# A vision tower on one core: two attention stages without loops, and another way to the maxima and the normalisation in its quantised MLP

## The diff under test

The loops over pairs in the first stage (on ScalarE, VectorE and TensorE; GpSimd keeps its own) and in the second attention (on all four engines) become straight sequences of the same steps. A maximum over partitions is no longer GpSimd's all-reduce: TensorE multiplies the column of maxima, broadcast to 128 columns, with the identity, so that each partition of the result holds all 128 values, and VectorE reduces that row. This is done twice for the weights, in steps 1 and 2 of the first stage, and twice in the MLP. In the down phase of the MLP VectorE adds epsilon and computes the shift, GpSimd takes the power, and ScalarE applies the normalisation, three tiles behind the tile it lowers. The small tiles for mean, root and shift are doubled there.

```diff
         step(t, t % 2, n // 2 - 1)
+def in_turn(step, n):
+    for t in range(n):
+        step(t, t % 2, t // 2)
...
         ps_qkT = ps_p[:, 0:3, :].rearrange("p a b -> p (a b)")
-        ps_o = ps("ps_o", [P, HEADS0 * VW])
+        ps_o = ps("ps_o", [P, HEADS0 * VW + P])
...
-                in_pairs(act, body, N)
+                in_turn(body, N)
                 for t in range(N, N + 3):
...
                             if t == 3:
-                                pool.wait_ge(wmax_ready, 2)
-                                nc.gpsimd.partition_all_reduce(wall[:, :], wmax[:, :], P,
-                                                               bass.bass_isa.ReduceOp.max
-                                                               ).then_inc(wall_ready, 1)
                                 norm(0)
...
+                def over_partitions(n):
+                    dve.wait_ge(wall_ready, n + 1)
+                    nc.vector.tensor_reduce(wall[:, n:n + 1], ps_o[:, HEADS0 * VW:HEADS0 * VW + P], AX.X,
+                                            ALU.max).then_inc(setup_dve, 1)
                 def scales():
-                    dve.wait_ge(wall_ready, 1)
+                    dve.wait_ge(setup_dve, 3)
                     nc.vector.tensor_scalar(S["wscale"][:, :], wall[:, :], 1e-6, 1.0 / 127.0,
                                             ALU.max, ALU.mult).then_inc(setup_dve, 1)
-                    dve.wait_ge(setup_dve, 2)
+                    dve.wait_ge(setup_dve, 4)
                     nc.vector.reciprocal(winv[:, :], S["wscale"][:, :]).then_inc(setup_dve, 1)
-                    dve.wait_ge(setup_dve, 3)
+                    dve.wait_ge(setup_dve, 5)
                 def quantise(n):
...
                             largest(t)
-                        else:
+                        if t:
+                            over_partitions(t - 1)
+                        if t == 2:
                             scales()
...
                     return ins
+                def widest(n):
+                    pe.wait_ge(wmax_ready, n + 1)
+                    nc.tensor.matmul(ps_o[:, HEADS0 * VW:HEADS0 * VW + P], wmax[:, n:n + 1].to_broadcast([P, P]),
+                                     ident[:, :], start=True, stop=True).then_inc(wall_ready, 1)
                 def scores(half):
...
                         wait(pe, att_ready, 2 * t - 2)
+                        if isinstance(t, int) and t in (2, 3):
+                            pe.wait_ge(setup_dve, t)
+                        if isinstance(t, int) and t in (1, 2):
+                            widest(t - 1)
                         for pr in range(PAIRS):
...
                 pe.wait_ge(setup_pool, 9)
-                in_pairs(pe, body, N)
+                in_turn(body, N)
                 body(N, 0, 0)
...
+        mv = [sb(f"mlp_mv{u}", [P, 2]) for u in range(2)]
+        rstd = [sb(f"mlp_rstd{u}", [P, 1]) for u in range(2)]
+        shift = [sb(f"mlp_shift{u}", [P, 1]) for u in range(2)]
         scale_x, scale_h = sb("scale_x", [P, 5]), sb("scale_h", [P, 5])
+        ps_m = ps("ps_m", [P, P])
         ps_x = ps("ps_x", [P, DC, W], BF16)
...
             "hmax_ready", "h_max", "h_all", "h_scale", "hq_up", "hq_ready", "down_done", "mlp_hb",
-            "mlp_res", "mlp_var", "mlp_rstd", "mlp_norm")}
+            "mlp_res", "mlp_var", "mlp_eps", "mlp_rstd", "mlp_shift", "mlp_norm")}
         def quantise(eng, unit, n):
...
             def _(pool):
                 nc.clear_and_free_semaphores(S["used_sems"])
-                for col, (ready, done) in ((scale_x, ("x_max", "x_all")), (scale_h, ("h_max", "h_all"))):
-                    pool.wait_ge(s[ready], 1)
-                    nc.gpsimd.partition_all_reduce(col[:, 1:2], col[:, 0:1], P,
-                                                   bass.bass_isa.ReduceOp.max).then_inc(s[done], 1)
-                    if col is scale_x:
-                        pool.wait_ge(s["x_scale"], 4)
-                        for n in range(1, CHUNKS):
-                            quantise(pool, nc.gpsimd, n)
+                pool.wait_ge(s["x_scale"], 5)
+                for n in range(1, CHUNKS):
+                    quantise(pool, nc.gpsimd, n)
                 def add_bias(t):
...
-                def root(t):
-                    wait(pool, s["mlp_var"], 2 * t + 2)
-                    wait_apart(pool, s["mlp_norm"], t)
-                    nc.gpsimd.tensor_scalar(rstd[:, :], mv[:, 1:2], EPS, None, ALU.add).then_inc(s["mlp_rstd"], 1)
-                    wait(pool, s["mlp_rstd"], 2 * t + 1)
-                    nc.gpsimd.tensor_tensor(rstd[:, :], rstd[:, :], neg_half[:, :],
+                def root(t, u):
+                    wait_apart(pool, s["mlp_eps"], t + 1)
+                    nc.gpsimd.tensor_tensor(rstd[u][:, :], rstd[u][:, :], neg_half[:, :],
                                             ALU.pow).then_inc(s["mlp_rstd"], 1)
-                pool.wait_ge(s["h_scale"], 4)
+                pool.wait_ge(s["h_scale"], 5)
                 add_bias(0)
                 add_bias(1)
-                root(0)
-                with pool.Fori(1, N - 1) as t:
-                    add_bias(t + 1)
-                    root(t)
-                root(N - 1)
+                root(0, 0)
+                add_bias(2)
+                root(1, 1)
+                with pool.Fori(1, N // 2 - 1) as pair:
+                    add_bias(2 * pair + 1)
+                    root(2 * pair, 0)
+                    add_bias(2 * pair + 2)
+                    root(2 * pair + 1, 1)
+                add_bias(N - 1)
+                root(N - 2, 0)
+                root(N - 1, 1)
...
             def _(dve):
...
                     dve.wait_ge(s[all_], 1)
+                    nc.vector.tensor_reduce(col[:, 1:2], ps_m[:, :], AX.X, ALU.max).then_inc(s[done], 1)
+                    dve.wait_ge(s[done], 1)
                     nc.vector.tensor_scalar(col[:, 2:3], col[:, 1:2], 1e-6, 1.0 / 127.0,
                                             ALU.max, ALU.mult).then_inc(s[done], 1)
-                    dve.wait_ge(s[done], 1)
+                    dve.wait_ge(s[done], 2)
                     nc.vector.reciprocal(col[:, 3:4], col[:, 2:3]).then_inc(s[done], 1)
...
                                             ALU.mult).then_inc(s[done], 1)
-                    dve.wait_ge(s[done], 3)
+                    dve.wait_ge(s[done], 4)
...
                     if on(t - 1, N):
-                        normalise(t - 1)
+                        centre(t - 1, 1 - u)
                     wait_apart(dve, s["mlp_res"], t + 1)
                     nc.vector.bn_stats(bn[:, :], h[:, t, :]).then_inc(s["mlp_var"], 1)
+                    wait(dve, s["mlp_norm"], t - 1)
                     wait_apart(dve, s["mlp_var"], 2 * t + 1)
-                    nc.vector.bn_aggr(mv[:, :], bn[:, :]).then_inc(s["mlp_var"], 1)
-                def normalise(t):
-                    wait(dve, s["mlp_rstd"], 2 * t + 2)
-                    nc.vector.tensor_scalar(h[:, t, :], h[:, t, :], mv[:, 0:1], rstd[:, 0:1],
-                                            ALU.subtract, ALU.mult).then_inc(s["mlp_norm"], 1)
+                    nc.vector.bn_aggr(mv[u][:, :], bn[:, :]).then_inc(s["mlp_var"], 1)
+                    wait_apart(dve, s["mlp_var"], 2 * t + 2)
+                    nc.vector.tensor_scalar(rstd[u][:, :], mv[u][:, 1:2], EPS, None, ALU.add).then_inc(s["mlp_eps"], 1)
+                def centre(t, u):
+                    wait(dve, s["mlp_rstd"], t + 1)
+                    nc.vector.tensor_scalar(shift[u][:, :], mv[u][:, 0:1], rstd[u][:, 0:1], -1.0,
+                                            ALU.mult, ALU.mult).then_inc(s["mlp_shift"], 1)
...
                     finish(t, t % 2)
-                normalise(N - 1)
+                centre(N - 1, 1)
...
             def _(act):
-                act.wait_ge(s["x_scale"], 4)
+                act.wait_ge(s["x_scale"], 5)
                 def gelus(n):
...
+                def normalise(t, u):
+                    wait(act, s["mlp_shift"], t + 1)
+                    nc.scalar.activation(h[:, bass.ds(t, 1), :].rearrange("p a d -> p (a d)"),
+                                         h[:, bass.ds(t, 1), :].rearrange("p a d -> p (a d)"), ACT.Identity,
+                                         scale=rstd[u][:, 0:1], bias=shift[u][:, 0:1]).then_inc(s["mlp_norm"], 1)
                 lower(0, 0)
                 lower(1, 1)
-                with act.Fori(1, N // 2) as pair:
+                lower(2, 0)
+                lower(3, 1)
+                normalise(0, 0)
+                with act.Fori(2, N // 2) as pair:
                     lower(2 * pair, 0)
+                    normalise(2 * pair - 3, 1)
                     lower(2 * pair + 1, 1)
+                    normalise(2 * pair - 2, 0)
+                for t in (N - 3, N - 2, N - 1):
+                    normalise(t, t % 2)
...
             def _(pe):
...
+                def over_partitions(col, ready, done):
```

(18 more changed lines are left out.)

## The computation

```python
h = _L0_tok_ref(x, ...)                                  # patches @ Wp + b + pos
h = _layernorm(h + _L0_attn_ref(h, ...))                 # 16 heads of 16, rotary, causal over 64 tokens
h = _layernorm(h + _L0_ffn_ref(h, ...))                  # quantised MLP 256 -> 1024 -> 256
h = _layernorm(h + _L1_attn_ref(h, ...))                 # 16 heads of 64, causal, rows of 4 tokens x 16 heads
h = _layernorm(h + _L1_ffn_ref(h, ...))                  # 8 experts, 2 of them for each token

def _quant_per_tensor(x):
    scale = jnp.maximum(jnp.max(jnp.abs(x)), 1e-6) / 127.0
    return (_ste_round(x / scale), scale)
def _qlinear(x2d, w, b):
    xq, sx = _quant_per_tensor(x2d)
    wq, sw = _quant_per_tensor(w)
    return (jnp.matmul(xq, wq.T) + b[None, :]) * (sw * sx)
h = _qlinear(x.reshape(-1, D), w1, b1)
h = jax.nn.gelu(h, approximate=False)
o = _qlinear(h, w2, b2)
```

## Where the time went without the edit

| what | value |
|---|---|
| time, median of 3 executions | 1628.39 us (1627.52 to 1629.56) |
| the profiled execution | 1630.63 us |
| its span, first to last instruction | 1628.8 us |
| mean granted TensorE clock | 0.902 |
| first stage, about | 0 to 392 us |
| MLP, about | 392 to 551 us |
| second attention, about | 551 to 1213 us |
| experts and combination | the rest |

### One profiled run, no edit

How to read it: one execution, slowest core, us unless ns; L and a number is a source line. 1 busy time by engine, 2 the same in 40 slices (tenths; PEclk the granted TensorE clock), 3 DMA queues, 4 the chain that set the end, 5 groups by cost and what they waited for, 6 DMA issues and landing times. The chain is left out here.

```text
span 1628.8 us, 42288 instructions
## 1 busy us (share of the span) xinstructions
PE 1344.4 (83%) x14879; PEld 1006.6 (62%) x14903; DVE 1080.2 (66%) x2201; ACT 777.5 (48%) x1455; POOL 550.0 (34%) x707
## 2 busy tenths in 40 slices
PE   5799999994856589998989898999850399999566
PEld 3577777773233378787878787888740244444344
DVE  3677777774878677766667676777649544444477
ACT  2244444442843355544545454555423266666354
POOL 3223333320646412222222221222117466666223
PEclk9899999996865599999999999999865599999899
DMA  6010100000000430000000000000014333333564
GB/s 279 2 78 0 77 0 0 0 1 0 1 1 0 142 74 9 12 5 12 5 12 8 9 8 9 8 9 8 9 55 153 142 125 134 129 135 129 187 211 151
DMA packets 34984, 94.83 MB, mean 58 GB/s; under 512 B 5296, under 2 KB 14640, under 8 KB 33712
## 3 DMA queue, kind: packets, MB, share of 16 engines
q1 hardware_dynamic: 24496, 63.10, 11.8%
q0 software_dynamic: 9216, 28.32, 5.0%
q10 hardware_dynamic: 1152, 1.64, 0.3%
HBM read 65.78 MB, written 27.26 MB: 57 GB/s over the span
## 5 line engine op out<-in xcount | busy, mean ns | idle before, releaser
L1103 POOL TENSOR_TENSOR normed<-probs,inv 128x512 f32<-128x512 f32 x64 | 66.7, 1042 | 506.6 <-DVE inv L1191 506.6
L78 PE MATMUL ps_p<-h1T_hi,wqkv_hi 128*128 128x256 bf16 x768 | 214.9, 280 | 7.8 <-DVE h1T_lo L1136 5.5
L79 PE MATMUL ps_p<-h1T_lo,wqkv_hi 128*128 128x256 bf16 x768 | 213.7, 278 | 0.0
L80 PE MATMUL ps_p<-h1T_hi,wqkv_lo 128*128 128x256 bf16 x768 | 213.3, 278 | 0.0
L1023 ACT COPY qkv<-ps_p 64x512 f32<-64x512 f32 x192 | 110.8, 577 | 182.6 <-PE ps_p L80 182.2
L1206 DVE TENSOR_TENSOR oT_lo<-ps_o,oT_hi 64x256 bf16<-64x256 f32 x256 | 108.0, 422 | 82.2 <-ACT oT_hi L1068 79.6
L1145 DVE COPY qkv<-ps_p 64x512 f32<-64x512 f32 x192 | 131.8, 688 | 14.4 <-PE ps_p L80 9.9
L1706 ACT COPY ps_eu<-bias_e 128x1024 f32 x72 | 73.1, 1017 | 92.8 <-DVE g L1743 81.0
L1782 PE MATMUL ps_eu<-we_hi,xT_hi 128*128 x288 | 110.8, 385 | 5.2 <-issue 2.1
L1068 ACT CAST oT_hi<-ps_o 64x256 bf16<-64x256 f32 x256 | 93.9, 367 | 34.5 <-PE ps_o L1312 32.3
L1782 PE MATMUL ps_eu<-we_hi,xT_lo 128*128 x286 | 109.4, 383 | 0.8
(11 more groups left out here) (281 smaller groups left out, 3730.6 us busy)
## 6 DMA issues: line engine op xcount, KB each, us to landing
pair_g<-gated_rows SPq DMA_DIRECT2D x32, 512.0 KB, 4.0
patches<-patches_in SPq DMA_DIRECT2D x3, 3072.0 KB, 9.8
stage_we<-we_in SPq DMA_DIRECT2D x16, 512.0 KB, 4.1
qkv<-fold_in SPq DMA_DIRECT2D x2, 2048.0 KB, 17.5
h_rows<-h SPq DMA_DIRECT2D x32, 128.0 KB, 1.7
bias_e<-be_in SPq DMA_DIRECT2D x1, 4096.0 KB, 14.8
tower_out<-c_final SPq DMA_DIRECT2D x32, 128.0 KB, 3.3
patches<-patches_in SPq DMA_DIRECT2D x1, 2304.0 KB, 7.9
```

Of the source, the lines that this page charges most:

```text
L78: nc.tensor.matmul(out, sh, mh, start=first and k == 0, stop=False)
L79: nc.tensor.matmul(out, sh, ml, start=False, stop=False)
L80: ins = nc.tensor.matmul(out, sl, mh, start=False, stop=last and k == n - 1)
```

## Timing with the edit

The edit saved 3.9% of the run time.

| | before | after |
|---|---|---|
| time, median | 1627.95 us (1627.24 to 1629.56) | 1564.03 us (1562.99 to 1566.46) |
| ratio, 95% interval | | 0.9608 (0.9592 to 0.9625) |
| span of the profiled execution | 1628.8 us | 1561.2 us |
| mean granted TensorE clock | 0.902 | 0.924 |

A forecast was written before the change was run, and what follows sets the result against it. TensorE was taken to bound the second attention and VectorE the MLP's down phase. Terms of 30 + 2 + 7 + 5.5 + 3 + 5 = 52.5 us, taken as 50, gave 1578 us, range 1560 to 1600.

The forecast's parts named there:

- the loop of the second attention: Second attention: TensorE idles in pairs of 2.45 and 2.48 us once per pass; writing the loop out removes 30 us.
- the first stage: First attention: 7 us saved where GpSimd idles behind the all-reduce and delays TensorE's embedding, and 2 us for loop pauses.
- a low clock in the MLP: MLP: TensorE's clock may stay low, so the sum of 52.5 us was taken as 50.
- the scale of the hidden values: MLP, hidden scale: GpSimd's late bias holds VectorE 4.73 us, of which 3 us are saved.
- seven passages of 4.9 us: Second attention: some seven passages between loop passes, each pausing TensorE 4.9 us, cost 34 us.
- a true wait for VectorE: Second attention: part of the loop's 34 us may be this, so only 30 us was taken as removed.
- The rival of the forecast: Written-out code: slow instruction fetch stops TensorE about 2 us in each of 32 + 16 steps; about 1650 us; slower: 0.04.
- The maxima: First attention and MLP: GpSimd's maxima over partitions cost more than the operation; 7, 5.5 and 3 us saved.
- the input scale: MLP, input scale: VectorE waits 6.71 us; a product and a reduction take about 1.2, so 5.5 us are saved.
- The loops of the first attention: First attention: far smaller pauses between loop passes than in the second attention; 2 us saved.
- The down phase: MLP, VectorE-bound: moving normalisation off VectorE and adding two small operations saves about 0.15 us a tile, 5 us in 32 tiles.

## Afterwards

### Why the prediction was right, and which of its terms were not

The forecast was 1578 us, 50 us less, and 64 us less was measured: the direction and most mechanisms were right, some sizes were not, and one link between the parts was not seen. The two profiled executions differ by 67.6 us, 17.6 more than forecast. Of these the loop of the second attention makes 7.0, the up phase of the MLP, which the forecast left out, 4.9, the first stage 4.2, and 2.5 were taken off the sum for a low clock in the MLP without need, as its terms there came nearly whole; the scale of the hidden values gave 0.7 less than forecast.

**Main cause: TensorE's jump back in the second attention.** The forecast said that the loop over pairs in the second attention stops TensorE at each passage from one pass to the next, that writing it out takes this away, and gave it 30 us. The stretch from the first to the last scores product fell from 604.5 to 567.5 us. With this loop written out on TensorE alone, and everything else as before, the kernel took 1592.15 us, 0.9774 of before (0.9751 to 0.9797); with it written out on the three other engines and kept on TensorE, 1627.49 us, 0.9996 (0.9983 to 1.0008). So the cost is TensorE's own, though the profile names VectorE for the first of the two pauses.

The 30 us rested on seven passages of 4.9 us, 34 in all, less 4 for a true wait for VectorE. There are five passages, one for each jump back, there is no such wait, and TensorE's timeline of the kernel before shows the term that was left out instead:

```profile
690.21 0.27 PE L1272 MATMUL ps_s<-qkv 128*64 128x64 f32 x1 [2.19 <-DVE qkv L1145]
692.83 1.97 PE L1272 MATMUL ps_s<-qkv 128*64 128x64 f32 x31 [2.36 <-issue]
...
695.35 0.42 PE L78 MATMUL ps_p<-h1T_hi,wqkv_hi 128*128 128x256 bf16 x1
...
695.97 0.27 PE L78 MATMUL ps_p<-h1T_hi,wqkv_hi 128*128 128x256 bf16 x1
```

The idle times of the five passages add up to 23.2 us. Behind them the same product takes 0.42 us and then 0.27 us again: behind the pair TensorE runs at the lower of its two levels, 1.2 GHz, for some microseconds (behind another passage the granted clock is 0.50 from 772 to 776 us). Over ten microseconds there it is 0.66, as the stretches view of the kernel before shows:

```profile
770.00:780.00 10.00, 7.80 (x89) 6.52 (x90) 3.09 (x6) 2.27 (x4) 0.04 (x1) 0.66 0.05 15
```

Over the ten microseconds from the pair of each of the five passages it is 0.83, 0.66, 0.83, 0.83 and 0.66. An estimate from these is 12 us lost to the clock. With the 23.2 us of idle time it makes 35, and 34.8 us is what the stretch lost where the loop alone was written out. The other 2 of the 37 us came only together with the rest of the change. That the forecast's 30 comes as near as it does is in part luck: two passages too many stood in for the clock.

Why it stops at all is the length of the pass. In TensorE's compiled program a pass of this loop has 2,161 instructions; the first attention's has 609, and there the instruction queue reads one packet in 240 us, and TensorE has no idle time over 0.8 us between 90 and 370 us. With the first attention's pass made 2,421 instructions long, its two jumps back cost 3.09 and 3.23 us and the queue read 29 packets in the same 240 us. The Trainium skill's page "Runtime: NRT & Kernel Launch" (Instruction fetch mechanics) gives TensorE's instruction memory as 2,048 instructions, refilled in blocks of 256. The three lengths here agree with it, 609 without and 2,161 and 2,421 with a pause. The page also says that a taken branch whose target is not in a window of two such blocks waits for a fetch. The wait is there, but a window of 512 instructions is not what the runs show: the pass of 609 is longer and was run again without a wait.

**Straight code is not slow.** The rival of the forecast, that thousands of instructions in a row are fetched too slowly, does not occur: TensorE is busy 100.00 us in 100 in the written-out stage while the queue brings 12 packets of instructions in the same 100 us. The forecast put this rival at about 1650 us; its own 2 us in each of 48 steps would have made about 1674.

**The maxima.** The forecast gave them 15.5 us: 7 in the first stage, 5.5 at the input scale, 3 at the hidden scale. With the maxima alone changed these were 8.2, 5.6 and 2.3 us. The forecast said that the all-reduce keeps GpSimd away for longer than it runs, and that others wait for it. This was right: in the first stage the all-reduce takes 0.37 us, but GpSimd does nothing for 5.56 us before it and 7.19 us behind it, as its timeline of the kernel before shows:

```profile
52.24 0.40 POOL L356 COPY h<-fresh 128x256 f32<-128x256 f32 x1 [10.07 <-DVE fresh L429]
58.20 0.37 POOL L381 PARTITION_ALL_REDUCE wall<-wmax  x1 [5.56 <-issue]
65.77 0.59 POOL L361 TENSOR_TENSOR rstd<-rstd,neg_half 128x1 f32<-128x1 f32 x1 [7.19 <-issue]
66.55 0.26 POOL L364 TENSOR_SCALAR shift<-mv,rstd 128x1 f32<-128x1 f32 x1 [0.19 <-POOL rstd L361]
```

The Trainium skill's "GPSIMD Engine Reference" (2.1 Instruction dispatch) says that the first call of a freshly loaded function pays about 6 us more for the load, with no instruction to be seen in the profile; the 5.56 us agree. One consequence was missed: GpSimd also quantises seven of the eight input chunks, and it began at 406.7 us, 6.5 us behind VectorE's chunk at 400.2 (1.7 us behind it with the maxima alone changed), so that the up phase ran late. With the maxima alone changed that phase shrank from 55.0 to 50.4 us, a term of 4.6 us that the forecast had at nothing.

**The loops of the first attention** were given 2 us. No kernel had them written out alone, so this term was not isolated. Between 90 and 330 us TensorE is busy 232.7 us before and 234.0 after; if that means half a per cent more work in the same time, an estimate is some 2 us in the stage. The whole first stage is 379.5 us against 383.4 and 384.5 in the two kernels that have the new maxima and the old loops, 4 to 5 us less. Unchanged first stages ended between 389.0 and 392.7 us from one kernel to another, so neither this nor the 8.2 us of the maxima can be told more finely. The kernel before has the longest of them: against the mean of the six, 390.2 us, the maxima alone gave 5.7 and the whole change 10.7.

**The down phase** was given 5 us and took 4.9 less, 78.9 in place of 83.8 us. In the kernels with the normalisation as before it stayed at 83.7 to 83.8 us, with the new maxima or without, so this gain goes to the new normalisation: a tile takes 0.16 us less, where the forecast said 0.15. No kernel had the new normalisation alone, so which of its parts matters is argued from the work taken off VectorE and not shown.

**What the sum could not do.** It added its terms. But where the long loop lies in TensorE's program decides whether a passage waits once or twice, and the products for the maxima moved it by 18 instructions. With nothing changed but 18 instructions that do nothing ahead of that loop, the kernel took 1605.96 us, 0.9864 of before (0.9839 to 0.9889), and the scores stretch 581.4 us. So the maxima alone gave 45 us, 24 of them in a stage that they do not touch; the written-out second attention alone gave 37; both together gave 53. Once the loop is written out its place no longer matters, and the forecast's total holds because it counted the loop's cost once.

In the blocks of 256 instructions that the Trainium skill's page "Runtime: NRT & Kernel Launch" (Instruction fetch mechanics) names, and counted from the program's start, the head of the loop lay at place 241 of a block in the kernel before. It lay at place 3 of the next one both with the maxima alone changed and with the 18 instructions added. The runs agree with such blocks: two pauses with one product between them at place 241, one pause at place 3, and one at place 93, where the kernel with the longer pass in the first attention had it.

The trace shows the reads. In the kernel before, one read of the instruction queue begins 0.3 to 0.9 us ahead of each of the five first pauses and another within 0.11 us of the start of each second pause; TensorE goes on 2.2 to 2.8 us behind the latter. With the 18 instructions added the queue has 91 packets in place of 96, one fewer for each jump back. So the second pause is a read of its own, for what lies behind the end of the block. One thing stays open: the compiled program has five products between the head of the loop and that end, and the trace shows one before TensorE stops.

### What to carry to other kernels

When an engine's idle time comes once per pass of a loop, count the instructions of a pass on that engine and look at the instruction queue: TensorE ran a pass of 609 instructions again without a read and without a pause, and stopped 2 to 5 us for one of 2,161. Write such a loop out (to shorten its pass may do as well, but was not tried); only the engine that stops needs it: TensorE alone gave the whole gain. And a gain in a stage that an edit does not touch may be the place of a loop: shift it by real instructions and measure again before the edit is praised or blamed.

### What the runs showed that was not expected

- Eighteen instructions without work, put ahead of the loop of the second attention, made a kernel of 1628 us 22 us faster.
- In the second attention a pair of pauses of 2.2 and 2.4 us, with one product between them, is followed by products of 0.42 in place of 0.27 us; a single pause of about 2 us mostly is not: behind those of the kernel with the maxima alone the scores products take 1.15 us together, as in the stretch without pauses, and the granted clock between 700 and 900 us of the kernel with 18 added instructions is 1.00.
- An idle operation in the source need not be in the compiled program, while waits that are already met come out as one instruction for two.
